# A two-layer graph attention kernel: the lead of the row gathers rises from 6 to 24 and is counted in hot products; the sums get a fourth bank, and the block scan lives in one

### Which function is being tuned?

```python
def _transformer_conv(x, src, dst, qw, qb, kw, kb, vw, vb, sw, sb):
    q = (x @ qw + qb).reshape(N, H, D)
    k = (x @ kw + kb).reshape(N, H, D)
    v = (x @ vw + vb).reshape(N, H, D)
    scale = 1.0 / jnp.sqrt(jnp.float32(D))
    alpha = jnp.einsum('ehd,ehd->eh', q[dst], k[src]) * scale
    m = jax.ops.segment_max(alpha, dst, num_segments=N)
    ex = jnp.exp(alpha - m[dst])
    denom = jax.ops.segment_sum(ex, dst, num_segments=N)
    w = ex / (denom[dst] + 1e-16)
    agg = jax.ops.segment_sum(w[:, :, None] * v[src], dst, num_segments=N)
    return agg.mean(axis=1) + x @ sw + sb

h = _transformer_conv(x, src, dst, ...)      # layer 1 weights
h = h + x @ lin1_w + lin1_b
out = _transformer_conv(h, src, dst, ...)    # layer 2 weights
out = out + h @ lin2_w + lin2_b
return _layernorm(x + out)
```

### Which lines change?

A gather of chunk c waits for an earlier step of its layer as before, but the distance is min(24, 6 + c // 4) in place of 24, and the step is counted when its hot product is done (`t_ready`), not when its logits are (`alpha_ready`). So 9 gathers of a layer start without a step in place of 25, and the distance is 24 again from chunk 72. The sums go round four banks in place of three; the fourth is the second bank of the scan, whose three small products move to free columns of the first. The transposed offsets and their copy come one slot later, with one wait more on the scan's chain, and a scan takes ten slots.

```diff
-LEAD = 24
+LEAD, LEAD_FIRST, LEAD_RISE = 24, 6, 4
...
-S_SLOTS = 9
+S_SLOTS = 10
+M_COL, L_COL, F_COL = 384, 500, 504
 TAIL_SLOTS = 24
-NB = 3
+NB, NU = 3, 4
...
         bank_s, bank_r = ps[:, 6, :], ps[:, 7, :]
+        ring_u = bank_u + [ps[:, 7, :]]
...
-                    if c > LEAD:
-                        pool.wait_ge(S["alpha_ready"], l * STEPS + c - LEAD)
+                    lead = min(LEAD, LEAD_FIRST + c // LEAD_RISE)
+                    if c > lead:
+                        pool.wait_ge(S["t_ready"], l * STEPS + c - lead)
...
-                if piece == 8:
+                if piece == 9:
                     act.wait_ge(S["off_tp"], s + 1)
...
-                if n >= NB:
-                    pe.wait_ge(S["u_added"], n - NB + 1)
+                if n >= NU:
+                    pe.wait_ge(S["u_added"], n - NU + 1)
                 pe.wait_ge(S["whot_ready"], n + 1)
                 for h in range(HEADS):
-                    last = nc.tensor.matmul(bank_u[n % NB][:, h * C1:(h + 1) * C1], whot[:, c % UN, h, :],
+                    last = nc.tensor.matmul(ring_u[n % NU][:, h * C1:(h + 1) * C1], whot[:, c % UN, h, :],
...
-                        last = nc.tensor.transpose(bank_r[0:2, n * 64:n * 64 + r], m_end[0:r, 2 * n:2 * n + 2],
+                        last = nc.tensor.transpose(bank_s[0:2, M_COL + n * 64:M_COL + n * 64 + r], m_end[0:r, 2 * n:2 * n + 2],
...
-                if piece == 7:
+                if piece == 8:
                     pe.wait_ge(S["off_ready"], s + 1)
+                    pe.wait_ge(S["scan_step"], s * SCAN_LINKS + 8)
```

More of the change, by code:

```diff
@@ L813, in scan @@
                     for n in range(2):
-                        last = nc.tensor.transpose(bank_r[0:r, 256 + 2 * n:258 + 2 * n], link_m[:, n, 0:r],
+                        last = nc.tensor.transpose(bank_s[0:r, L_COL + 2 * n:L_COL + 2 * n + 2], link_m[:, n, 0:r],
                                                    ident[0:2, 0:2])
@@ L818, in scan @@
                     pe.wait_ge(S["shrink_d_ready"], s + 1)
-                    nc.tensor.matmul(bank_r[:, 300:302], ones[:, :], shrink_d[:, :],
+                    nc.tensor.matmul(bank_s[:, F_COL:F_COL + 2], ones[:, :], shrink_d[:, :],
                                      start=True, stop=True).then_inc(S["factor_mm"], 1)
-                if piece == 7:
+                if piece == 8:
                     pe.wait_ge(S["off_ready"], s + 1)
+                    pe.wait_ge(S["scan_step"], s * SCAN_LINKS + 8)
                     for h in range(HEADS):
@@ L1106, in step_add @@
                 bin_acc = acc[:, bass.ds(b, 1), :].rearrange("p o c -> p (o c)")
-                V.tensor_tensor(bin_acc, bank_u[n % NB][:, 0:CW], bin_acc, ALU.add).then_inc(S["u_added"], 1)
+                V.tensor_tensor(bin_acc, ring_u[n % NU][:, 0:CW], bin_acc, ALU.add).then_inc(S["u_added"], 1)
             def scan(l, j, piece):
@@ L1124, in scan @@
                     dve.wait_ge(S["m_end_tp"], s + 1)
-                    V.tensor_tensor_scan(run_f[:, 1:r + 1], carry_f[:, p0:p0 + r], bank_r[0:2, 0:r],
+                    V.tensor_tensor_scan(run_f[:, 1:r + 1], carry_f[:, p0:p0 + r], bank_s[0:2, M_COL:M_COL + r],
                                          run_f[:, 0:1], ALU.add, ALU.max)
                     ln(V.tensor_tensor_scan(rev(run_b[:, BLK - r:BLK]), carry_b[:, STEPS - p0 - r:STEPS - p0],
-                                            rev(bank_r[0:2, 64:64 + r]),
+                                            rev(bank_s[0:2, M_COL + 64:M_COL + 64 + r]),
                                             -BIG, ALU.add, ALU.max))
@@ L1139, in scan @@
                     dve.wait_ge(S["link_tp"], s + 1)
-                    ln(V.tensor_copy(link_c[0:r, :], bank_r[0:r, 256:260]))
+                    ln(V.tensor_copy(link_c[0:r, :], bank_s[0:r, L_COL:L_COL + 4]))
                     dve.wait_ge(S["shrink_ready"], s + 1)
@@ L1156, in scan @@
                     dve.wait_ge(S["factor_mm"], s + 1)
-                    ln(V.tensor_scalar(shrink_1[:, :], bank_r[:, 300:302], 1.0, None, ALU.subtract))
+                    ln(V.tensor_scalar(shrink_1[:, :], bank_s[:, F_COL:F_COL + 2], 1.0, None, ALU.subtract))
                     V.tensor_scalar(factor[:, :], shrink_1[:, :], first_hot[:, j:j + 1], 1.0,
```

### Where does the old version spend its time?

One profiled execution on the slowest core, in us unless ns is written; L12 is line 12 of the kernel. 1 busy time (PEld: TensorE's weight loads), 2 busy tenths in 40 slices (PEclk: granted clock), 3 DMA queues, 4 the chain that ended last, 5 costly groups with the idle time before them and its releaser, 6 DMA issues. The chain is left out here.

```text
span 1507.0 us, 33819 instructions
## 1 busy us (share of the span) xinstructions
PE 1080.6 (72%) x6752; PEld 839.2 (56%) x6752; DVE 976.7 (65%) x5154; ACT 848.0 (56%) x2738; POOL 753.2 (50%) x801
## 2 busy tenths in 40 slices
PE   3766667777777676778864567777777777677896
PEld 3534556555555564567843345555555555556775
DVE  2775657675757565689834546757566657566897
ACT  1464455565656565677523435565656565656875
POOL 7255655666666656600055655565666666653000
PEclk7677888999888989999976687898989898989998
DMA  4112222222222222200021222222222222211001
GB/s 123 38 55 63 64 63 68 66 66 65 64 66 64 65 64 64 65 30 15 8 76 53 65 61 63 62 68 65 66 66 64 64 66 64 66 54 52 16 2 43
DMA packets 51521, 87.13 MB, mean 58 GB/s; under 512 B 16270, under 2 KB 24740, under 8 KB 51332
## 3 DMA queue, kind: packets, MB, share of 16 engines
q0 software_dynamic: 25024, 51.30, 12.5%
q10 hardware_dynamic: 17216, 27.80, 6.1%
q1 hardware_dynamic: 9091, 5.89, 1.4%
HBM read 81.58 MB, written 3.34 MB: 56 GB/s over the span
## 5 line engine op out<-in xcount | busy, mean ns | idle before, releaser
L591 ACT ACTIVATE whot<-apart,below 128x128 f32<-128x128 bf16 x1664 | 563.3, 389 | 331.9 <-PE ps L793 267.0
L793 PE MATMUL ps<-gathered,whot 128*128 x3328 | 612.3, 315 | 99.0 <-issue 63.6
L781 PE MATMUL ps<-table,hot_t 128*128 x2496 | 484.1, 308 | 219.3 <-issue 88.6
L793 PEld LDWEIGHTS ps<-gathered,whot 128*128 128x128 f32 x3328 | 496.4, 215 | 183.7 <-issue 145.0
L1076 DVE SCALAR_TENSOR_TENSOR junk<-ps,gathered 128x129 f32<-128x129 f32 x1664 | 413.2, 286 | 275.0 <-PE ps L781 140.3
L452 POOL DMA_INDIRECT gathered<-in_x,src_e x391 | 374.8, 958 | 266.9 <-DVE junk L1076 92.3
L452 POOL DMA_INDIRECT gathered<-h_rows,src_e x391 | 374.6, 958 | 238.0 <-PE ps L793 93.8
L781 PEld LDWEIGHTS ps<-table,hot_t 128*128 128x128 bf16 x2496 | 264.8, 106 | 334.2 <-issue 281.1
L1107 DVE TENSOR_TENSOR acc<-ps,acc 128x258 f32 x832 | 351.4, 422 | 150.0 <-PE ps L793 123.4
L575 ACT ACTIVATE apart<-col_b,ndl_e 128x128 bf16<-128x128 bf16 x742 | 286.8, 387 | 0.4 <-issue 0.3
L1076 DVE DVE_READ_ACCUMULATOR junk<-ps,gathered 128x1 f32 x1664 | 136.1, 82 | 0.0
(11 more groups left out here) (188 smaller groups left out, 574.8 us busy)
## 6 DMA issues: line engine op xcount, KB each, us to landing
dl_bc<-local_dst_rows ACTq DMA_DIRECT2D x102, 256.0 KB
gathered<-in_x,src_e POOLq DMA_INDIRECT x391
gathered<-h_rows,src_e POOLq DMA_INDIRECT x391
h_rows<-table SPq DMA_DIRECT2D x6, 256.0 KB, 2.3
out<-x_rows SPq DMA_DIRECT2D x6, 256.0 KB
dl_bc<-local_dst_rows SPq DMA_DIRECT2D x2, 256.0 KB
table<-in_L_gnn_q_w ACTq DMA_DIRECT2D x2, 128.0 KB
table<-in_L_gnn_k_w ACTq DMA_DIRECT2D x2, 128.0 KB
```

The source lines that it names most:

```text
L591: last = nc.scalar.activation(whot[:, c % UN, h, :], apart[:, c % UN, :], ACT.Exp, scale=FAR, bias=below[:, j % 2, h, o:o + 1])
L781: last = nc.tensor.matmul(bank_t[n % NB][:, 0:CW], hot_t[:, n // BC % 2, t % BC, :], table[:, bass.ds(b, 1), part, :].rearrange("p o c -> ...
L793: last = nc.tensor.matmul(bank_u[n % NB][:, h * C1:(h + 1) * C1], whot[:, c % UN, h, :], gathered[:, bass.ds(slot, 1), :].rearrange("p o c ...
```

### How fast was the old version?

| of the profiled execution | value |
|---|---|
| its own time, and its span in the trace | 1508.93 us, 1507.0 us |
| TensorE matmul, busy | 1080.6 us (72%) |
| VectorE, busy | 976.7 us (65%) |
| ScalarE, busy | 848.0 us (56%) |
| GpSimd, busy | 753.2 us (50%), of it 374.8 and 374.6 us in 2 x 391 gathers |
| mean granted TensorE clock | 0.86 of full speed |
| DMA, mean rate over the span | 58 GB/s |

### Faster or slower?

Run time went down by 0.99%.

The changed kernel takes 1486.14 us (median of 10 runs, 1482.53 to 1492.87) against 1500.28 us before, a ratio of 0.9901 (95% interval 0.988 to 0.9922): faster by 14 us, where 32 us was forecast. The profiled execution took 1492.2 us with a span of 1490.2 us.

What follows compares the result with a forecast made beforehand. At each layer's start no engine's work was taken to bound the kernel: unhindered gathers run one after another while other engines stand still. 18 + 12 + 5 - 3 = 32 us less gave about 1467 us, range 1438 to 1488 us.

Steps and rivals of the forecast that it cites:

- The gathers' new place: First 72 steps of each layer: 16 gathers moved there from the unhindered run, where GpSimd has idle time; no cost given.
- The gain at layer 2's start: Start of layer 2: of 26.7 us of stops, 18 us were expected back.
- The gain of the preparation: Preparation: of 20.6 us of stops, about 12 us back; loads and TensorE's short products keep part of the time.
- The banks and the later slot: Within the steps: a later slot and fourth bank give 5 us at the end, two additional slots cost 3 us together.
- The reading of the stops: Layer starts and preparation: stops read as code that can't be fetched while gathers fill the DMA engines; rows show only coincidence.
- The way to a slower kernel that the forecast named: Stops go with each gather wherever made, nothing comes back, and rows land late: about 1520 us with two slots; slower 0.06.
- rows that land late: First steps: rows fetched only 6 steps ahead cost a few tenths of a microsecond in some 40 steps of either layer.

### Why the predicted gain came out too large

The main cause: a gather holds up the rest of the kernel by about 1.3 us at a layer's start and in the steps behind it alike, so moving 16 of them from the one place to the other paid most of the gain back. Left out of the starts of the kernel before, these 32 gathers are worth 42 us (a ratio of 0.9723 to the kernel before on the same chip); made later, as the change does, with banks and scan as before, they are worth 18.9 us (0.9876); with the new banks 14 us remain (0.9901). Equal prices would have left no gain at all. In the traces before and after a gather that left a start took 1.5 us with it and one that arrived behind brought 1.2 us; why it is cheaper there is not shown.

The forecast of 1467 us added up 18 us at layer 2's start, 12 us in the preparation and 2 us from the banks and the scan. That the measured 1486 us still lies in the range of 1438 to 1488 us is in part luck, since the preparation gave 10 us more than forecast while 26 us were missing from the sum.

- **The gathers' new place was taken as free. This step failed.** The forecast said that they would be made in the first 72 steps, "where GpSimd has idle time", and gave that no term (the lead has in fact caught up by step 48, the step that the gather of chunk 72 waits for). The stretch from step 18 to 50 of layer 1 grew from 48.7 to 62.8 us and that from 14 to 50 of layer 2 from 56.7 to 68.8 us: 26.2 us that the sum lacked. It is not the scan: with banks and scan changed and the lead of before the two took 52.4 and 57.4 us, and with the new lead alone 61.7 and 69.0 us. It is the gathers: when the changed kernel leaves out 16 gathers of each layer, every fourth from chunk 12 to 72, where the lead rises by one, the two take 48.8 and 53.7 us. Idle time of GpSimd was the wrong thing to look at, since the price falls on the engines beside it.
- **The gain at layer 2's start was right**, 18 us forecast and 18.3 us measured to step 14.
- **The gain of the preparation was mis-sized**, 12 us forecast and 22.3 us measured. The forecast had kept 8 of the 20.6 us of the stop back for loads and short products. After the change TensorE does them with hardly a pause, and step 0 has its logits at 31.7 us instead of 54.0.
- **The banks and the later slot were given the wrong sign.** The forecast had 5 us from a fourth bank for the sums and a later slot for the scan's offsets, and 3 us lost to two more slots; with the lead of before they cost 2.9 us (ratio 1.0019). TensorE's wait for the sums went from 14.5 to 12.5 us, and its wait of 18.9 us for the scan's offsets mostly became one for another link of the scan (13.6 us). With banks and scan changed alone, its wait for VectorE's logits before the first product of a step (the hot product) was 107.8 us, against 81.4 us before. Time taken from one wait turned up in another.
- **The reading of the stops was half right.** That the gathers cause them is shown. The forecast read them as code that can't be fetched "while gathers fill the DMA engines", and that is not what the runs show: where plain transfers of the same size into the same slots took the place of the 16 gathers of each layer that were left out, they cost nothing (ratio 0.9644 with them, 0.9629 without). Nor did the end of a stop wait for code. In the preparation before, TensorE stands still between matmuls that wait for nothing in the profile:

```profile
32.73 0.95 POOL L452 DMA_INDIRECT gathered<-in_x,src_e  x1 [0.30 <-issue]
32.89 0.17 PE L684 MATMUL ps<-acc,ends 128*97 128x7 f32 x1 [1.93 <-issue]
33.98 0.95 POOL L452 DMA_INDIRECT gathered<-in_x,src_e  x1 [0.30 <-issue]
34.99 0.37 PE L693 MATMUL ps<-ident,x_rows 128*128 128x128 f32 x1 [1.93 <-issue]
...
38.49 0.37 PE L693 MATMUL ps<-ident,x_rows 128*128 128x128 f32 x1 [3.12 <-issue]
```

TensorE goes on from 42 us. The DMA view of before from 14 to 50 us lists three queues (packets, MB, share of 16 engines), and the instruction queues, which the view from 50 to 62 us does list, are not among them; so TensorE went on without a new block of code, as far as the records show:

```profile
q0 software_dynamic: 707, 1.44, 13.9%
q1 hardware_dynamic: 620, 0.62, 6.5%
q10 hardware_dynamic: 197, 0.11, 1.0%
```

At layer 2's start it is the same: from 776 to 807.5 us the DMA view lists only the queue of the gathers (769 packets, 1.57 MB), although ScalarE's first stop ended at 791.51 us.

The Trainium skill, in "Runtime: NRT & Kernel Launch", section on instruction fetch mechanics, says that code is fetched ahead in 16 KiB blocks and the fetch is mostly hidden. The trace agrees in that no stop ended with a block of code that had come; the blocks that it lists elsewhere are of 8,192 and of 16,384 bytes.

What ScalarE waited for in these two stops, "remote" in the view, can be found in the trace's records of semaphores: TensorE's count of the products that make a bin's table rose at 791.49 and 807.59 us, 0.02 us before ScalarE went on, though the last such products had started at 782.42 and 794.42 us. So it was TensorE's finishing, or the signal of it, that came late.

- **The way to a slower kernel that the forecast named had the right mechanism and too large a size.** The forecast said that the stops might go with each gather wherever it is made, so that all of the gain comes back: 26.2 of 40.6 us came back. Its other half, rows that land late, hardly showed: TensorE's wait for landed rows rose from 15.8 to 21.6 us over the whole span.

What stays open is how a gather holds engines that have no wait on it. Its bytes alone are ruled out; its making on GpSimd and its scattered reads are not separated. The records narrow it down. The busy time of VectorE and ScalarE in steps 18 to 50 of layer 1 hardly changed (27.68 and 28.11 us, 20.75 and 20.02 us), so what grew lies between the instructions. Paired step by step, the time from the modelled end of a hot product on TensorE to the start of its logits on VectorE has a mean of 2.3 us there before and 3.3 us after; with the 16 gathers left out it is 2.3 us, and with plain transfers in their place 2.3 us. In steps 14 to 50 of layer 2 it is 2.1, 3.4, 2.2 and 2.1 us.

Part of the longer stretches is also TensorE's clock, whose mean grant was 0.61 of full speed in steps 18 to 50 of layer 1 after the change and 0.71 before, with the engine busy for 33.31 and 30.59 us: by the busy time 2.7 of the 14.1 us.

### What carries over to other kernels?

When work is moved to where its own engine is idle, price it by the engines beside it: cut both traces at the same steps and divide the change of each stretch by the operations that left or arrived. Moving an operation gains only what it costs less at its new place, and only fewer operations, or another way to make them, gain the rest. Here that is about 41 us for 32 of the 782 gathers.

### What did the runs show of the hardware?

A gather of 128 rows costs the rest of this kernel 1.3 us, measured by leaving out 32 of them in two places: among chunks 12 to 72 of either layer of the changed kernel (41 us) and at the layers' starts of the kernel before (42 us). Run without a pause, gathers follow each other every 0.95 + 0.30 = 1.25 us. The Trainium skill, in "DMA: Bandwidth & Descriptors", section on the anatomy of one DMA on GpSimd's path, calls the time to make descriptors small. The trace shows each of these gathers keeping GpSimd for 0.96 us on average (374.8 us for 391); if that time is the making of descriptors, which no run here shows, it is not small.

Plain transfers of the same 64 KB issued by SyncE cost nothing that these runs can measure (0.9644 against 0.9629 without them, with intervals that overlap), though the DMA rate of steps 18 to 50 rose to 80 GB/s from 64 GB/s in the changed kernel.
